# Routed expert layer: padded rows, zeroed token sums filled by adding scatters, and a tail on two engines

## The chip, the cores and the metric

The kernel runs on one core of one Trainium2 chip. The metric is the device time of one execution in microseconds. Three runs of the kernel before are shown: 502.8, 519.6 and 807.8 us, median 519.62. The profiled execution took 505.4 us.

## What is computed

One block of a decoder over 8 sequences of 256 tokens with 128 features. First a cross attention against a context of 1601 rows per sequence: each token takes the context row with the largest score, and these 256 rows are the memory of a 16-head attention with one shared key and value head. Then a feed-forward part over all 2048 tokens, which is the part that the change is about:

```python
logits = flat @ router_w.T + router_bias            # 2048 x 32 experts
topk_scores, topk_idx = top_k(softmax(logits), 4)   # 4 experts per token
topk_scores = topk_scores / topk_scores.sum(-1)
h = silu(einsum('nd,ehd->neh', flat, gate_w)) * einsum('nd,ehd->neh', flat, up_w)
expert_out = einsum('neh,edh->ned', h, down_w)
out = (sel * topk_scores[:, :, None]).sum(axis=1)   # sel: the rows of the 4 chosen experts
out = out + silu(flat @ sgate_w.T) * (flat @ sup_w.T) @ sdown_w.T
x = x + tanh(g_ffn) * out
```

Here flat is the layer norm of the attention's result, 128 features, and a hidden size of 128 per expert. The shared part (sgate, sup, sdown) has a hidden size of 512. All sizes are fixed, float32 throughout the feed-forward part.

## The kernel before

The attention is a software pipeline over the 8 sequences in five stages. Step c works on stage 0 of sequence c, stage 1 of sequence c-1, and so on, and each engine has its order of instructions written out by hand for a step (pe_step, act_step, dve_step, pool_step, sp_step). Step 10 (st.c == B + 2) and step 11 (B + 3) are the last two, with orders of their own. In step 10, SP issues the two shift rows of the last sequence (lines 294 and 295), that TensorE's exp products (line 472) need, then the writes and reads of the attention sums of sequence 6 (lines 245 to 251). TensorE computes the ranks of routing group 2 after eight of the exp products (line 619).

Routing is done in five groups of token tiles. VectorE finds the 4 best experts of each token, and the rank of each choice within its expert. From this comes pos_i, the row in a buffer in HBM, xs_scr, in which every expert has a region of its own. GpSimd scatters each token's row four times, once per choice (line 383, 64 indirect DMAs of 128 rows). Such a row has 130 words: 128 features, the row in y_tok to which the result goes, and the routing weight.

When all ranks are known, SP and ScalarE write 128 rows of padding behind each of the 32 regions (pads, line 1235; 20 on SP, 12 on ScalarE), seen as 16 pieces of 8 rows. VectorE makes the list of items: one item is 128 rows of one expert, 96 items in 48 pairs. SP loads the items' numbers, then the pairs' rows into a ring of 16 (line 1269).

For each pair, TensorE transposes the rows (pe_xs, line 1277), multiplies by gate and up of each item's expert (line 1303) and, two pairs later, by down (line 1329). ScalarE copies the transposed rows, does the silu (line 1312) and writes y times the routing weight into a ring of 8 (line 1339). VectorE copies the weights (line 1292) and multiplies silu by up (line 1320). GpSimd scatters each item's 128 result rows into y_tok in HBM, 2048 x 4 rows of 128 words, each row with a place of its own (line 1346). Padding rows point past its end and are dropped by the bounds check.

The shared expert is computed in four groups of 512 tokens, each in four chunks of 128 hidden units (two products each) and four down products. Groups 0 and 1 are done in steps 10 and 11, and the 16 units of groups 2 and 3 stand at fixed places between the pairs (LATE).

The tail: SP waits for all scatters, loads y_tok in 8 units of two token tiles, 512 KB each (line 1413). VectorE adds the four rows of each token and the shared part in three additions per unit (lines 1423, 1425, 1427). SP stores each unit (line 1417).

SP, ScalarE and GpSimd each issue DMAs in their own order. Those of SP and of ScalarE run on a hardware queue each, GpSimd's on a software queue.

Of the kernel before, what the change touches and what calls it, by code (L numbers as in the profile page):

```python
# [16 lines left out]
NT = B * L // 128  # L17
# [6 lines left out]
ROW = D + 2  # L24
# [6 lines left out]
LATE = {5 + 5 * i // 2: (2 + i // 8, i % 8) for i in range(16)}  # L31
# [26 lines left out]
def build(nc, x, ctx_rows, ctx_t, wq_t, wk_rep, wv_t, wc_t, kmask, g_xattn, g_ffn, table, dest, pad_rows, router_t, router_bias,  # L58
          gate_up_t, down_t, sgate_t, sup_t, sdown_t, out):
    ctx = ExitStack()  # L60
    with ctx:
# [16 lines left out]
        y_tok = nc.dram_tensor("y_tok", (B * L * K, D), F32).ap()  # L78
# [88 lines left out]
        tiles_i = sb("tiles_i", [128, E], U32)  # L167
        pad_row = sb("pad_row", [128, E], U32)
# [12 lines left out]
        pair_sum = wide[:, 4096:5120].rearrange("p (b t k d) -> p b t k d", b=2, t=2, k=2)  # L181
        counts = wide[:, 6144:6144 + 6 * (E + 1)].rearrange("p (c e) -> p c e", c=6)
        pad = wide[0:16, 2048:2048 + 8 * ROW]
# [203 lines left out]
        def pool_weights(pool, g):  # L387

            t0, n = GROUPS[g]
            if g == 0:  # L390
                pool.wait_ge(table_loaded, 32)
            if g >= POW_FROM:
# [553 lines left out]
        def dve_step(dve, st):  # L946
            if st.c == B + 2:
                dve_neg(dve, st)
# [72 lines left out]
        pad_loaded = sem("pad_loaded")  # L1021
# [8 lines left out]
        y_scattered = [sem(f"y_scattered{i}") for i in range(YRING)]  # L1030
        y_loaded = [sem(f"y_loaded{i}") for i in range(NT // 2)]
        summed, result_ready, out_stored = sem("summed"), sem("result_ready"), sem("out_stored")
# [144 lines left out]
        def pe_late_chunk(pe, n, c):  # L1177

            pe.wait_ge(sh_hid, SHC * n + c)
            if c == 0:  # L1180
                pe.wait_ge(sh_copied, 2)
                pe.wait_ge(shared_added, n)
            xs = x2_all[:, n * 512:(n + 1) * 512]
            nc.tensor.matmul(ring[:, 2], sgate_sb[:, c], xs, start=True, stop=True)
            nc.tensor.matmul(ring[:, 3], sup_sb[:, c], xs, start=True, stop=True).then_inc(sh_done, 1)  # L1185
# [43 lines left out]
        def pads(eng, engine, first, n):  # L1229
# [4 lines left out]
            for row in rows:  # L1234
                eng.dma_start(xs_scr[bass.ds(row, 128)].rearrange("(p r) n -> p (r n)", p=16), pad).then_inc(padded, 16)  # L1235
# [7 lines left out]
        def sp_items(sp):  # L1243

            sp.wait_ge(pad_loaded, 16)
            sp.dma_start(xs_scr[E * CAP:E * CAP + 128].rearrange("(p r) n -> p (r n)", p=16), pad).then_inc(dump_set, 16)
# [6 lines left out]
            pads(sp, mybir.EngineType.SP, 16, 4)  # L1253
# [6 lines left out]
            for q in range(PAIRS):  # L1260
# [3 lines left out]
                if old >= 0:  # L1264
                    sp.wait_ge(xs_done, old + 1)
                    sp.wait_ge(y_copied, 2 * (old + 1))
                    sp.wait_ge(y_scattered[old % YRING], 32 * (old // YRING + 1))
# [65 lines left out]
        def act_y(act, q):  # L1333

            act.wait_ge(y_done, q + 1)
            if q >= YRING:
                act.wait_ge(y_scattered[q % YRING], 32 * (q // YRING))
            for w in range(2):
                nc.scalar.activation(y_sb[:, q % YRING, w], lg[:, q % 2, 128 * w:128 * w + 128], ACT.Copy,  # L1339
                                     scale=xt[:, q % XRING, w, D + 1:D + 2]).then_inc(y_copied, 1)  # L1340

        def pool_y(pool, q):

            for w in range(2):
                pool.wait_ge(y_copied, 2 * q + w + 1)
                nc.gpsimd.indirect_dma_start(  # L1346
                    out=y_tok, out_offset=bass.IndirectOffsetOnAxis(ap=xt_u[:, q % XRING, w, D:D + 1], axis=0),
                    in_=y_sb[:, q % YRING, w], in_offset=None, bounds_check=B * L * K - 1, oob_is_err=False).then_inc(y_scattered[q % YRING], 16)

        def pe_items(pe):  # L1350

            pe.wait_ge(sh_copied, 2)
            pe.wait_ge(items_loaded, 32)
            for q in range(2):
                pe_xs(pe, q)
            for q in range(PAIRS + 2):
                if q % 4 == 2:
                    n = min(8, 2 * (PAIRS + 2 - q))
                    experts = item_values(mybir.EngineType.PE, 2 * (q - 2), n, 0)
# [179 lines left out]
```

## Time and profile before

| | |
|---|---|
| profiled execution | 505.4 us |
| its span | 503.3 us |
| runs shown | 502.8, 519.6, 807.8 us |
| first and last scatter of y | 359.2 and 482.5 us |
| busy: PE, DVE, ACT, POOL | 375.0, 293.4, 202.6, 240.8 us |
| mean granted TensorE clock | 0.79 of full speed |

PE is TensorE's matmuls, PEld its weight loads, DVE VectorE, ACT ScalarE, POOL GpSimd. SPq and ACTq are the instructions with which SP and ScalarE issue DMAs. A row of the timeline has its start and its length in us, engine, line, operation, output<-input, and in brackets the idle time of the engine ahead of it and what ended it. Tiles that share one allocation have one name: wide holds among others the y ring, the shared part and the padding; stacks the item rows' ring; gu_sb is also where the tail's rows are loaded; probs holds the copied weights and the hidden units.

### The profile page before, as it was taken

What the parts mean: (1) busy time and instruction counts of PE and PEld (TensorE: products, weight loads), DVE (VectorE), ACT (ScalarE), POOL (GpSimd) and SP (SyncE); (2) the same over time, 40 slices, a digit from 0 to 9 for tenths busy, and PEclk for the clock granted to TensorE, in tenths of its full rate; (3) what the DMA queues carried; (4) which work ended last, traced back from release to release, by engine and by line L of the source; (5) the groups of instructions that cost most, each with busy time, mean ns of one, the idle gap of its engine ahead of it and who ended that gap; (6) DMA issues with size and microseconds to landing.
All of it is one profiled execution on the core that took longest, in us unless ns stands there. A gap on an engine that the chain in (4) does not pass through costs nothing.

```text
span 503.3 us, 6780 instructions
## 1 busy us (share of the span) xinstructions
PE 375.0 (75%) x1848; PEld 206.0 (41%) x1848; DVE 293.4 (58%) x693; ACT 202.6 (40%) x489; POOL 240.8 (48%) x310
## 2 busy tenths in 40 slices
PE   0768889889988999787968983735999999982000
PEld 0333333334343243322314232405978978972000
DVE  1258696876888998989447546611344544440017
ACT  1313146435555265542334550211566666542000
POOL 1234424233142345644635477730377777777730
PEclk9957679795998599976565686957899999997555
DMA  7749563431424134241230231396543333321048
GB/s 206 221 152 231 170 168 106 91 107 31 78 90 92 38 103 105 62 98 37 48 75 27 75 76 57 64 126 94 128 112 86 100 92 99 82 71 43 2 134 283
DMA packets 40212, 51.06 MB, mean 101 GB/s; under 512 B 8966, under 2 KB 31634, under 8 KB 38896
## 3 DMA queue, kind: packets, MB, share of 16 engines
q1 hardware_dynamic: 29024, 32.06, 27.6%
q10 hardware_dynamic: 5520, 9.06, 6.6%
q0 software_dynamic: 5632, 9.53, 6.0%
q8 instruction: 15, 0.25, 0.2%
q14 instruction: 21, 0.17, 0.1%
HBM read 31.95 MB, written 17.47 MB: 98 GB/s over the span
## 4 chain that ended last, share of the span: by engine, by line
PE 47%; DVE 16%; DMA 10%; POOL 9%; SPq 6%; issue 6%; ACT 3%; ACTq 3%; POOLq 0%; DVEq 0%
PE ring L441 11%; PE ring L1303 7%; POOL y_tok L1346 6%; PE ring L451 5%; DMA att_den<-att_scr 4%; DVE row_max L863 4%; PE lg L472 3%; PE pv L486 3%; SPq L1235 3%; POOL xs_scr L383 3%; PE lg L1329 3%; DMA att_scr<-att_raw 2%; DVE att_den L914 2%; DMA y_tok<-wide,stacks 2%; PE ring L1185 1%
## 5 line engine op out<-in xcount | busy, mean ns | idle before, releaser
L1346 POOL DMA_INDIRECT y_tok<-wide,stacks x96 | 95.2, 992 | 55.2 <-ACT wide L1339 32.6
L863 DVE TENSOR_REDUCE row_max<-ring 128x2 f32<-128x512 f32 x128 | 84.4, 686 | 29.5 <-PE ring L451 28.2
L707 ACT ACTIVATE probs<-lg 128x512 f32<-128x512 f32 x112 | 63.2, 603 | 63.4 <-PE lg L472 60.6
L383 POOL DMA_INDIRECT xs_scr<-pay,pos_i x64 | 62.8, 981 | 25.4 <-issue 17.5
L441 PE MATMUL ring<-wide,q_t 128*128 128x400 f32 (+1 forms) x128 | 72.3, 700 | 1.9 <-ACT q_t L735 0.9
L451 PE MATMUL ring<-k_max,stacks 48*128 48x256 bf16 x256 | 56.2, 319 | 19.6 <-DVE row_max L863 19.3
L1303 PE MATMUL ring<-probs 128*128 128x128 f32 x384 | 53.6, 284 | 1.0 <-DVE probs L1320 0.9
L346 POOL DMA_INDIRECT mem<-in_ctx_rows,row_at x16 | 16.2, 1011 | 74.4 <-DVE row_at L851 73.8
L1303 PEld LDWEIGHTS ring<-probs 128*128 128x128 f32 x384 | 48.7, 199 | 3.4 <-issue 2.5
L451 PEld LDWEIGHTS ring<-k_max,stacks 48*128 48x128 bf16 x256 | 21.5, 104 | 67.0 <-DVE row_max L863 41.0
L699 ACT COPY wide<-ring 128x401 f32<-128x401 f32 (+1 forms) x64 | 31.4, 493 | 42.7 <-PE ring L441 39.2
L472 PE MATMUL lg<-stacks,k_exp 50*128 50x512 bf16 x112 | 44.7, 444 | 1.1 <-DMA stacks<-shift_lo 0.7
L1320 DVE TENSOR_TENSOR probs<-probs,ring 128x256 f32<-128x256 f32 x48 | 20.1, 418 | 40.9 <-ACT probs L1312 23.5
L486 PE MATMUL pv<-probs,v_aug 128*32 128x512 f32 x256 | 41.6, 781 | 0.0
L441 PEld LDWEIGHTS ring<-wide,q_t 128*128 128x128 f32 x128 | 28.2, 247 | 29.7 <-issue 14.3
L1339 ACT ACTIVATE wide<-lg,stacks 128x128 f32<-128x128 f32 x96 | 30.0, 364 | 24.3 <-DMA y_tok<-wide,stacks 16.1
L1329 PE MATMUL lg<-down_sb,probs 128*128 x192 | 30.5, 282 | 5.8 <-ACT wide L1339 5.7
L842 DVE MAX8 top<-wide 128x8 f32<-128x1601 f32 x16 | 29.0, 1815 | 7.0 <-ACT wide L699 7.0
L1329 PEld LDWEIGHTS lg<-down_sb,probs 128*128 128x128 f32 x192 | 26.3, 194 | 10.8 <-issue 10.7
L847 DVE FIND_INDEX8 top_at<-top,wide 128x8 uint32<-128x1601 f32 x16 | 29.1, 1820 | 0.0
L1292 DVE COPY probs<-gu_sb 128x256 f32 x96 | 26.0, 315 | 4.2 <-issue 2.9
L1312 ACT ACTIVATE probs<-ring 128x256 f32<-128x256 f32 x48 | 18.6, 387 | 13.6 <-PE ring L1303 13.2
(152 smaller groups left out, 493.2 us busy)
## 6 DMA issues: line engine op xcount, KB each, us to landing
wide<-in_ctx_t SPq DMA_DIRECT2D x8, 800.5 KB, 5.2
stacks<-xs_scr SPq DMA_DIRECT2D x96, 65.0 KB, 1.9
gu_sb<-in_gate_up_t ACTq DMA_DIRECT2D x4, 1024.0 KB, 7.7
gu_sb<-y_tok SPq DMA_DIRECT2D x8, 512.0 KB, 6.7
stacks<-stacks SPq DMA_DIRECT2D x8, 384.0 KB, 4.4
down_sb<-in_down_t ACTq DMA_DIRECT2D x4, 512.0 KB, 8.0
att_scr<-att_raw SPq DMA_DIRECT2D x32, 64.0 KB, 2.2
q_scr<-q_parts SPq DMA_DIRECT2D x24, 64.0 KB, 2.0
```

Source lines behind the costliest of these rows:

```text
L383: nc.gpsimd.indirect_dma_start(out=xs_scr, out_offset=bass.IndirectOffsetOnAxis(ap=pos_i[:, t, k:k + 1], axis=0), in_=pay[:, t % (RING * L ...
L441: nc.tensor.matmul(ring[:, i % 2, 0:CHUNK[c]], q_t[:, p, 128 * t:128 * t + 128], ctx_sb[:, p, CSTART[c]:CSTART[c] + CHUNK[c]], start=True, ...
L451: last = nc.tensor.matmul(ring[:, 2 + n % 2, 256 * w:256 * w + 256], q_max[:, p, h * L + 128 * t:h * L + 128 * t + 128], k_max[:, p], star ...
L472: nc.tensor.matmul(exp_bank(st, n), k_exp[:, p, 128 * j:128 * j + 128], q_exp[:, p, 512 * c:512 * c + 512], start=True, stop=True).then_in ...
L486: last = nc.tensor.matmul(pv[32 * g:32 * g + 32], v_aug[:, p, j], probs[:, j, 512 * c:512 * c + 512], start=(j == 0), stop=(j == LT - 1))
L699: nc.scalar.copy(score_sb[:, t, CSTART[c]:CSTART[c] + CHUNK[c]], ring[:, i % 2, 0:CHUNK[c]]).then_inc(score_copied, 1)
L707: nc.scalar.activation(probs[:, j, 512 * c:512 * c + 512], exp_bank(st, n), ACT.Exp, scale=DH ** -0.5).then_inc(exp_done, 1)
L863: nc.vector.tensor_reduce(row_max[:, p, t, 2 * hp:2 * hp + 2], ring[:, 2 + n % 2].rearrange("p (w m) -> p w m", w=2), AX.X, ALU.max).then_ ...
L1303: last = nc.tensor.matmul(ring[:, q % 2, 256 * w + 128 * c:256 * w + 128 * c + 128], w_item[:, q % 4, w, HID * c:HID * c + HID], xs_t[:, q ...
L1329: last = nc.tensor.matmul(lg[:, q % 2, 128 * w:128 * w + 128], hid[:, q % 2, w], down_sb[:, bass.ds(experts[w], 1)].rearrange("p o n -> p ...
L1339: nc.scalar.activation(y_sb[:, q % YRING, w], lg[:, q % 2, 128 * w:128 * w + 128], ACT.Copy, scale=xt[:, q % XRING, w, D + 1:D + 2]).then_ ...
L1346: nc.gpsimd.indirect_dma_start(out=y_tok, out_offset=bass.IndirectOffsetOnAxis(ap=xt_u[:, q % XRING, w, D:D + 1], axis=0), in_=y_sb[:, q % ...
```

## The change

Rows of xs_scr have 144 words (576 bytes), the last 14 of them zero. The padding is written as 128 rows, not as 16 pieces of 8 rows, 24 pads on SP and 8 on ScalarE. y_tok is replaced by three sums y_acc of 2048 + 128 rows. Each item's scatter adds its rows to one of them, in turn, at the token's row (padding rows add to the 128 rows behind), with a wait for the last scatter into the same sum. The sums are zeroed by three DMAs that SP issues in step 10. Three chunks of shared group 2 are done ahead of the items, and the other 13 units stand three pairs apart. The down product follows one pair behind instead of two. The tail loads three sums per unit on two queues, and GpSimd does two of the eight units.

```diff
-ROW = D + 2
+ROW = 144
-LATE = {5 + 5 * i // 2: (2 + i // 8, i % 8) for i in range(16)}
+EARLY = 3
+POOL_UNITS = (2, 5)
+DVE_UNITS = (0, 1, 3, 4, 6, 7)
+NACC = 3
+LATE = {4 + 3 * (i - EARLY): (2 + i // 8, i % 8) for i in range(EARLY, 16)}
-        y_tok = nc.dram_tensor("y_tok", (B * L * K, D), F32).ap()
+        y_acc = [nc.dram_tensor(f"y_acc{i}", (B * L + 128, D), F32).ap() for i in range(NACC)]
@@ sp_step, step B + 2, ahead of sp_shift
                 sp.dma_start(pad, pad_rows).then_inc(pad_loaded, 16)
+                sp.wait_ge(zero_set, 1)
+                for a in range(NACC):
+                    sp.dma_start(y_acc[a].rearrange("(p r) d -> p r d", p=128), zero.unsqueeze(1).broadcast_to([128, B * L // 128 + 1, D])).then_inc(acc_zeroed, 16)
@@ dve_step, step B + 2
+                dve.wait_ge(score_done, 8 * B)
+                nc.vector.memset(zero, 0.0).then_inc(zero_set, 1)
                 dve_neg(dve, st)
                 dve_shift_parts(dve, st)
@@ shared chunks ahead of the items
+        def pe_early_chunk(pe, c):
+            pe.wait_ge(sh_hid, SHC * 2 + max(c - 1, 0))
+            if c == 1:
+                pe.wait_ge(sh_copied, 2)
+            late_products(2, c, (2, 0)[c % 2])
@@ pads
-                eng.dma_start(xs_scr[bass.ds(row, 128)].rearrange("(p r) n -> p (r n)", p=16), pad).then_inc(padded, 16)
+                eng.dma_start(xs_scr[bass.ds(row, 128)], pad).then_inc(padded, 16)
@@ sp_items
-            pads(sp, mybir.EngineType.SP, 16, 4)
+            pads(sp, mybir.EngineType.SP, 16, 8)
@@ act_y
-                act.wait_ge(y_scattered[q % YRING], 32 * (q // YRING))
+                wait_added(act, q - YRING)
@@ pool_y
                 pool.wait_ge(y_copied, 2 * q + w + 1)
+                a, turn = (2 * q + w) % NACC, (2 * q + w) // NACC
+                if turn:
+                    pool.wait_ge(y_added[a], 16 * turn)
                 nc.gpsimd.indirect_dma_start(
-                    out=y_tok, out_offset=bass.IndirectOffsetOnAxis(ap=xt_u[:, q % XRING, w, D:D + 1], axis=0),
-                    in_=y_sb[:, q % YRING, w], in_offset=None, bounds_check=B * L * K - 1, oob_is_err=False).then_inc(y_scattered[q % YRING], 16)
+                    out=y_acc[a], out_offset=bass.IndirectOffsetOnAxis(ap=xt_u[:, q % XRING, w, D:D + 1], axis=0),
+                    in_=y_sb[:, q % YRING, w], in_offset=None, compute_op=ALU.add).then_inc(y_added[a], 16)
@@ pe_items
+            for c in range(EARLY):
+                pe_early_chunk(pe, c)
             pe.wait_ge(sh_copied, 2)
             pe.wait_ge(items_loaded, 32)
-            for q in range(2):
-                pe_xs(pe, q)
-            for q in range(PAIRS + 2):
+            pe_xs(pe, 0)
+            pe.wait_ge(sh_hid, SHC * 2 + 2)
+            for q in range(PAIRS + 1):
...
+                if q < PAIRS:
+                    pe_gate_up(pe, q)
+                if q == 0:
+                    pe_xs(pe, 1)
                 if q + 2 < PAIRS:
                     pe_xs(pe, q + 2)
-                if q < PAIRS:
-                    pe_gate_up(pe, q)
                 if q in LATE:
...
-                if q >= 2:
-                    at = (q - 2) % 4 * 2
-                    pe_down(pe, q - 2, experts[at:at + 2])
+                if q >= 1:
+                    at = (q - 1) % 4 * 2
+                    pe_down(pe, q - 1, experts[at:at + 2])
@@ sp_tail (act_tail loads the odd units and stores units 2 and 5)
+            for a in range(NACC):
+                sp.wait_ge(y_added[a], 16 * ITEMS // NACC)
+            for u in range(0, NT // 2, 2):
+                load_unit(sp, u)
...
+        def load_unit(eng, u):
+            for a in range(NACC):
+                rows = y_acc[a][0:B * L].rearrange("(t p) d -> p t d", p=128)
+                eng.dma_start(y_in[:, 2 * u:2 * u + 2, a], rows[:, 2 * u:2 * u + 2]).then_inc(y_loaded[u], 16)
@@ dve_sum (pool_sum is the same on GpSimd)
+            nc.vector.tensor_tensor(pair_sum[:, i % 2, :, 0], y[:, :, 0], y[:, :, 1], ALU.add).then_inc(summed, 1)
+            nc.vector.tensor_tensor(pair_sum[:, i % 2, :, 1], y[:, :, 2], shared[:, 2 * u:2 * u + 2], ALU.add).then_inc(summed, 1)
+            dve.wait_ge(summed, 2 * i + 2)
+            nc.vector.tensor_tensor(to, pair_sum[:, i % 2, :, 0], pair_sum[:, i % 2, :, 1], ALU.add).then_inc(result_ready, 1)
@@ block.gpsimd
+            nc.gpsimd.memset(pay[:, :, :, D + 2:ROW], 0.0).then_inc(pay_set, 1)
...
             run(pool, pool_step)
+            pool.wait_ge(acc_zeroed, 16 * NACC)
             for q in range(PAIRS):
                 pool_y(pool, q)
+            for i, u in enumerate(POOL_UNITS):
+                pool_sum(pool, i, u)
@@ block.scalar
-                    act_pads(act, 20, 8)
-                if c == 1:
-                    act_pads(act, 28, 4)
+                    act_pads(act, 24, 8)
```

## Rows read from the trace of the kernel before

**Rows 1.** The page's first part: busy us, share of the span, instructions.

```profile
PE 375.0 (75%) x1848; PEld 206.0 (41%) x1848; DVE 293.4 (58%) x693; ACT 202.6 (40%) x489; POOL 240.8 (48%) x310
```

**Rows 2.** Line 1346: durations (min/median/max ns), idle time before, landing.

```profile
L1346 POOL DMA_INDIRECT y_tok<-wide,stacks x96: 982/983/1099, 359.2 to 482.5; - x96
...
  issue: 22.6, 74
...
DMA to landing us min/median/max: 2.1/2.3/4.1
```

**Rows 3.** Chain of waits in order of time: start us, us, what.

```profile
358.25 0.89 PE ring L1303 x8
359.81 0.89 PE ring L1303 x8
...
362.26 0.86 PE ring L1184 x2
...
484.75 3.96 DMA gu_sb<-y_tok
```

**Rows 4.** Timelines of five engines, step 10, 274 to 306 us.

```profile
274.80 0.23 DVE L942 TENSOR_TENSOR logits<-misc,bias_sb 128x64 f32<-128x64 f32 x1 [0.30 <-PE misc L591]
...
276.69 0.56 SPq L294 DMA_DIRECT2D stacks<-shift_hi  x1
...
279.22 0.60 PE L472 MATMUL lg<-stacks,k_exp 50*128 50x512 bf16 x2 [0.30 <-DMA stacks<-shift_lo]
...
284.92 0.98 POOL L383 DMA_INDIRECT xs_scr<-pay,pos_i  x1 [4.79 <-DVE pos_i L1102]
...
304.66 0.96 POOL L383 DMA_INDIRECT xs_scr<-pay,pos_i  x1 [0.30 <-issue]
```

**Rows 5.** Timelines of SP, ACT and PE, pads to first item, 322 to 352 us.

```profile
322.42 8.87 SPq L1235 DMA_DIRECT2D xs_scr<-wide  x8
...
335.49 9.39 SPq L1235 DMA_DIRECT2D xs_scr<-wide  x12
346.88 8.72 SPq L1269 DMA_DIRECT2D stacks<-xs_scr  x16
...
323.00 10.33 ACTq L1235 DMA_DIRECT2D xs_scr<-wide  x8
...
334.81 2.08 PE L1145 MATMUL ring<-x_all,sgate_sb 128*128 128x512 f32 x2 [9.38 <-DVE stacks L1175]
...
349.50 0.42 PE L1277 MATMUL pv<-ident,stacks 128*128 128x128 f32 x2 [4.14 <-DMA stacks<-xs_scr]
...
351.95 1.92 PE L1303 MATMUL ring<-probs 128*128 128x128 f32 x8
```

**Rows 6.** Groups by line, 484 to 504 us: busy us, mean ns, idle before.

```profile
L1423 DVE TENSOR_TENSOR wide<-gu_sb 128x512 f32<-128x512 f32 x8 | 5.5, 685 | 31.1 <-DMA gu_sb<-y_tok 31.1
L1427 DVE TENSOR_TENSOR wide<-wide 128x256 f32<-128x256 f32 x8 | 3.4, 425 | 0.3
```

**Rows 7.** Timeline of ACT at the start, 4 to 9 us.

```profile
4.63 0.46 ACTq L1464 DMA_DIRECT2D x_in<-in_x  x1
5.11 3.53 ACTq L785 DMA_DIRECT2D tab<-in_table  x1
```

**Rows 8.** The page's sixth part, DMA issues: KB each, us to landing.

```profile
x_in<-in_x ACTq DMA_DIRECT2D x1, 896.0 KB, 8.2
```

**Rows 9.** Windows: stretch, us, busy by engine, granted clock, DMA share, GB/s.

```profile
275.00:284.00 9.00, 8.17 (x34) 2.10 (x35) 6.50 (x29) 4.94 (x11) 4.21 (x6) 0.69 0.30 68
...
322.00:347.00 25.00, 12.57 (x44) 7.47 (x43) 7.78 (x29) 3.08 (x5) 7.75 (x8) 0.73 0.83 108
...
360.00:430.00 70.00, 69.42 (x518) 60.10 (x517) 33.18 (x105) 44.27 (x135) 53.52 (x55) 1.00 0.39 100
...
489.00:494.00 5.00, 0.00 (x0) 0.00 (x0) 4.79 (x10) 0.00 (x0) 0.00 (x0) 0.50 1.05 405
```

**Rows 10.** Line 346, the gathers of memory rows: landing of the 16.

```profile
DMA to landing us min/median/max: 2.5/3.0/7.9
```

More of the change, by code:

```diff
@@ L181, in build @@
         pair_sum = wide[:, 4096:5120].rearrange("p (b t k d) -> p b t k d", b=2, t=2, k=2)
+        pool_pair = wide[:, 5120:6144].rearrange("p (b t k d) -> p b t k d", b=2, t=2, k=2)
         counts = wide[:, 6144:6144 + 6 * (E + 1)].rearrange("p (c e) -> p c e", c=6)
-        pad = wide[0:16, 2048:2048 + 8 * ROW]
+        pad = wide[:, 2048:2048 + ROW]
+        tiles_i = wide[:, 6368:6368 + E].bitcast(U32)
+        pad_row = wide[:, 2200:2200 + E].bitcast(U32)
+        zero = wide[:, 2304:2304 + D]
         y_sb = wide[:, 4096:6144].rearrange("p (b w n) -> p b w n", b=YRING, w=2)
@@ L1266, in sp_items @@
                     sp.wait_ge(y_copied, 2 * (old + 1))
-                    sp.wait_ge(y_scattered[old % YRING], 32 * (old // YRING + 1))
+                    wait_added(sp, old)
                 for w in range(2):
@@ L1390, in dve_items @@
                 dve_weights(dve, q, experts[2 * q:2 * q + 2])
+            dve_shared_add(dve, 0)
+            for c in range(EARLY):
+                dve_early_chunk(dve, c)
+            dve_shared_add(dve, 1)
             for q in range(PAIRS + 1):
@@ L1406, in sp_tail @@
         def sp_tail(sp):
-            for b in range(YRING):
-                sp.wait_ge(y_scattered[b], 32 * PAIRS // YRING)
+            for a in range(NACC):
+                sp.wait_ge(y_added[a], 16 * ITEMS // NACC)
             sp.wait_ge(weights_copied, PAIRS)
-            rows = y_tok.rearrange("(t p k) d -> p t (k d)", p=128, k=K)
-            for u in range(NT // 2):
-                sp.dma_start(y_in[:, 2 * u:2 * u + 2].rearrange("p t k d -> p t (k d)"), rows[:, 2 * u:2 * u + 2]).then_inc(y_loaded[u], 16)
@@ new lines, in pool_sum @@
+        def pool_sum(pool, i, u):
+            if i == 0:
+                pool.wait_ge(shared_added, 4)
+            pool.wait_ge(y_loaded[u], 16 * NACC)
+            y = y_in[:, 2 * u:2 * u + 2]
+            to = part_sum[:, 2 * u:2 * u + 2]
+            nc.gpsimd.tensor_tensor(pool_pair[:, i % 2, :, 0], y[:, :, 0], y[:, :, 1], ALU.add).then_inc(pool_summed, 1)
+            nc.gpsimd.tensor_tensor(pool_pair[:, i % 2, :, 1], y[:, :, 2], shared[:, 2 * u:2 * u + 2], ALU.add).then_inc(pool_summed, 1)
+            pool.wait_ge(pool_summed, 2 * i + 2)
+            nc.gpsimd.tensor_tensor(to, pool_pair[:, i % 2, :, 0], pool_pair[:, i % 2, :, 1], ALU.add).then_inc(pool_result, 1)
@@ L1492, in _ @@
             dve.wait_ge(shared_added, 4)
-            for u in range(NT // 2):
-                dve_sum(dve, u)
+            for i, u in enumerate(DVE_UNITS):
+                dve_sum(dve, i, u)
 def kernel(**inp):
```

90 lines of the change are left out of this document (56 added, 34 removed).

## The prediction

> **What bounds the kernel now.** I read the page first, then the chain of waits, then the timeline of the last 240 us engine by engine. The profiled execution took 505.4 us, span 503.3 and 2.1 around it; the three runs shown are 502.8, 519.6 and 807.8, so it stands 14 us below their median and near the lowest. All sums are made against 505.4. No engine is full over the span [rows 1], so the stages have to be read one by one.
>
> In the expert stage GpSimd is the bound. Its 96 scatters of y run from 359.2 to 482.5 us, 0.983 us each, and between two that wait for nothing stand 22.6 / 74 = 0.305 us of its sequencer: a distance of 1.288 us [rows 2]. TensorE's gate and up products of successive pairs of items start 1.56 us apart, 0.78 for each scatter [rows 3]. So in that stage only two things count: when the first scatter starts, and how far apart they are.
>
> Ahead of it the order is serial. At 276.69 us SP issues the shift rows of the last batch, at 279.22 TensorE's exp products start on them, the ranks of group 2 stand behind eight of these, GpSimd gets its positions at 284.92 and scatters without a pause until 305.6 [rows 4]. The last batch and its group follow; the pads are issued from 322.4 to 344.9, the first item loads at 346.88, and TensorE has its first item at 349.50 [rows 5].
>
> The end is 18.7 us: the last scatter has landed at 484.6, the first 512 KB has been loaded 4.0 us behind the issue at 484.75 [rows 3], VectorE sums eight units in 0.69 + 0.43 + 0.43 = 1.55 us each [rows 6], and a store follows.
>
> **The zeroing.** SP gets three writes of 2176 rows of 512 bytes, 3264 KB in all. They stand in its step 10 ahead of the shift rows, and wait for a memset that VectorE does at the head of its own step 10, behind the logits that end at 275.03 [rows 4]. The memset and three issues are little beside what they put into the queue. The nearest rows are the load of x, 896 KB in pieces of 512 bytes like these: it is issued at 4.63, and the DMA instruction behind it on the same queue, where an undisturbed one needs 0.46 us, is held for 3.53 us and free at 8.64 [rows 7, 8]. That is 4.0 us for 896 KB, and for 3.64 times as much 14.6 us. From 275.1 the queue is free at 289.7, where the shift rows were issued at 276.69: **+13.0 us**. Everything on SP behind them is moved as well: the writes and reads of the attention sums, for which VectorE waits. GpSimd's positions need the ranks, which stand behind the exp products on TensorE, so nothing covers it. Bounds: at the fastest rate of the trace, 405 GB/s in the tail [rows 9], 8.2 us and +6.6; at the rate of the pads, 108 GB/s at a DMA share of 0.83, so 130 [rows 9], 25.7 us and +24. I take the row that is alike in piece size.
>
> **The scatters that add.** A scatter now also waits until the one three before it, into the same sum, has landed. A plain one lands 2.3 us (2.1 to 4.1) from its start, its own 0.98 inside [rows 2]. Three at 1.288 take 3.86 us, so a plain scatter has 1.3 us to spare. What an adding one needs, no row shows. Lower end: the same 2.3 us; then the wait costs nothing, and the register move of the bounds check is gone too, which gives at best the distance of the scatters of x, 0.96 + 0.30 = 1.26 us [rows 4]: 95 x (1.26 - 1.288) = -2.7 us. Upper end: it reads the old rows as the gathers do (3.0 us [rows 10]) and then writes as the scatters do (2.3), one after the other, 5.3 us, with 0.3 to start again: 5.6 / 3 = 1.87 us, +55 us. No row is nearer to one end than to the other, since reading and writing of different rows may overlap or not; I take the middle, 3.8 us to land: (3.8 + 0.3) / 3 = 1.37 us, 95 x 0.08 = **+7.8 us**. A longer instruction on GpSimd would cost in the same place, and is held in that value. Behind a waiting scatter stand only scatters; ScalarE's y copies and through them TensorE are then held, which is free while GpSimd is behind anyway. The wait for the zeroed sums ahead of the first scatter is over some 50 us before it.
>
> The Trainium skill (Collectives: The Full Stack, section on the bandwidth ceiling) says that an add in the DMA engines needs two source reads per piece, which halves the rate where reading is the limit. The item stage has a DMA share of 0.39 [rows 9]; by the rule alone it stays far from full and the distance stays at 1.26 us, which is the first rival below.
>
> **Pads and first item.** 33 pads of 16 pieces of 4160 bytes become 33 of 128 pieces of 576. The old ones went out slowly, 8 in 8.87 us on SP and 8 in 10.33 on ScalarE, while 16 loads of 128 pieces of 520 bytes took 8.72, 0.545 each [rows 5]. So SP's first 8 take 4.4 us, the item rows 4.2 as now, the other 16 8.7: the last is out at 339.7 and the first load 2.0 later, at 341.7 instead of 346.88, -5.2. ScalarE's 8 end 5.9 us earlier, and the second shared group with them. But three shared chunks now stand on TensorE ahead of the first item: two double products of 2.08 us each at the clock of 334.8, so 12.5 us for three, or 5.2 at the 0.86 us of later ones [rows 3, 5]. The room is the 4.1 us of idle time before the first item and the 5.9. At the slow clock nothing is gained, at the fast one all: between 0 and -5.2 I take **-2**. Larger rows of x have the same number of pieces, and cost GpSimd nothing; the memset of their padding stands at the start, ahead of the queue's first wait.
>
> The first down product now stands behind one gate and up group less (1.92 us at that clock [rows 5]) and one transposed pair less (0.42 [rows 5]): **-2.3** (bounds -0.9, the group at the 0.89 of [rows 3], and -2.8, two transposed pairs). Moving 3 of 16 shared pieces out of the items and spreading the rest is free, since TensorE's 1.56 us a pair stay under GpSimd's 2.5.
>
> **The tail.** VectorE's six units of three operations at 0.43 are 6 x 1.35 = 8.1 us instead of 12.2, with GpSimd's two beside them: -4.1. Against it, each unit needs three loads of 128 KB in pieces of 512 bytes instead of one of 512 KB, so the first sum starts about 1 us later; and 3.1 MB at the rate of the item stage, 100 GB/s at share 0.39, so 256 [rows 9], need 12.3 us, as long as the sums needed before. **-2** (bounds -4.1 and +2).
>
> **Sum.** 505.4 + 13.0 + 7.8 - 2 - 2.3 - 2 = 519.9. I forecast **520 us**, 2.9% slower.
>
> **Rivals.**
> First, the adding scatter lands within 3.5 us, so GpSimd keeps 1.26 us. For it: the 1.3 us of slack. 505.4 + 13.0 - 2.7 - 2 - 2.3 - 2 = 509 us, no change within 2%.
> Second, read and write are serial, or GpSimd builds more per row: a distance of 1.5 to 1.87 us, +20 to +55, so 532 to 567 us. For it: a gather takes longer than a scatter (3.0 to 2.3) for as many bytes.
> Third, on the other side: the zero rows don't hold up the shift rows. For it: the 13 us rest on one load at the start, beside other loads, while the DMA engines have a share of only 0.30 here [rows 9]. With no delay, the plain distance and the gains at their upper bounds: 505.4 - 5.2 - 2.8 - 2.7 - 4.1 = 491 us. It decides if the shift rows land less than some 4 us later than now.
>
> **How the numbers follow.** The forecast's case 0.32, the first rival 0.31, the second 0.26, the third 0.11. Two per cent, about what a measurement of this kernel can tell from no change, is 10 us. Slower by over 2%: the second and nine tenths of the forecast's case, 0.55; within 2%: 0.34; faster: 0.11. The range 498 to 550 leaves out the worse half of the second rival (distances over 1.69 us) and the better half of the third; the forecast's own is 510 to 532.
>
> **What would show it.** Shift rows issued near 290 us, and exp products near 292. Distances of the adding scatters of 1.37 us, with idle time released by the DMA of the one three before; at 1.26 the first rival holds, and a longer instruction in place of a wait shows in its mean. The last pad out 5 us sooner behind its start, the first scatter 7.4 us behind the first item; VectorE waiting for loads between its units in the tail. The forecast falls if the shift rows are not held, or if the landing of an adding scatter is far from 3.8 us.

## The result, and the profile after

The changed kernel takes 566.75 us (median of 10 runs, 560.4 to 575.3), the kernel before 514.3 us (median of 10, 502.8 to 807.8). The ratio is 1.116 with a 95% interval of 1.109 to 1.123: 11.6% slower, where 2.9% was forecast. The medians are over all executions, the ratio compares those within 1.5% of the fastest of their kernel, and the profiled execution of the changed kernel, 570.0 us, is not among these. Both kernels scatter by some per cent from run to run, and in the traces below the stretch that differs most is the attention stage. So the account is made by stretches of single traces, each of which repeats better than the whole.

The profiled execution of the changed kernel has a span of 568.2 us, 64.9 more than that of before. The page's first part and the software queue's row (packets, MB, share of 16 engines), and of line 1390, GpSimd's adding scatter, the durations (min/median/max ns), what ended its idle time (us, times), and the landing:

```profile
PE 393.3 (69%) x1848; PEld 217.0 (38%) x1848; DVE 290.6 (51%) x688; ACT 199.8 (35%) x489; POOL 300.6 (53%) x317
...
q0 software_dynamic: 16384, 12.07, 15.7%
...
L1390 POOL DMA_INDIRECT y_acc<-wide,stacks x96: 1557/1562/1687, 367.1 to 545.0; - x96
...
  ACT wide L1375: 20.0, 14
  issue: 19.5, 64
  DMA y_acc<-wide,stacks: 5.5, 18
...
DMA to landing us min/median/max: 3.2/3.3/4.7
```

Beside [rows 2] one number explains most of the result: the instruction itself takes 1.562 us instead of 0.983. The distance from one scatter's start to the next is 177.9 / 95 = 1.873 us instead of 1.298. The wait for the scatter three before is nearly absent: 18 times GpSimd's idle time ends with it, 5.5 us in all, and 0.30 of each is the sequencer's usual time. GpSimd is busy 59.8 us longer in all [rows 1], its six additions in the tail included.

The start of step 10 on SP in the trace after (timeline: start, length), against [rows 4]:

```profile
281.79 7.29 SPq L309 DMA_DIRECT2D y_acc<-wide  x3
289.12 4.37 SPq L300 DMA_DIRECT2D stacks<-shift_hi  x1
293.54 1.37 SPq L301 DMA_DIRECT2D stacks<-shift_lo  x1
...
296.84 1.03 PE L482 MATMUL lg<-stacks,k_exp 50*128 50x512 bf16 x2 [10.83 <-DMA stacks<-shift_lo]
```

The shift rows stand behind the zero rows, as forecast: their first issue alone is held for 4.37 us instead of 0.56, and TensorE idles 10.83 us until they land.

Pads and first item in the same trace, against [rows 5] (SP and ACT issues, TensorE's first two of the early shared products, its first item and its first gate and up group):

```profile
340.16 3.99 SPq L1271 DMA_DIRECT2D xs_scr<-wide  x8
...
340.84 3.91 ACTq L1271 DMA_DIRECT2D xs_scr<-wide  x8
...
346.31 10.06 SPq L1271 DMA_DIRECT2D xs_scr<-wide  x16
357.80 17.52 SPq L1305 DMA_DIRECT2D stacks<-xs_scr  x31
...
355.83 1.02 PE L1201 MATMUL ring<-x_all,sgate_sb 128*128 128x512 f32 x2
356.69 1.02 PE L1202 MATMUL ring<-x_all,sup_sb 128*128 128x512 f32 x2
...
360.98 0.38 PE L1313 MATMUL pv<-ident,stacks 128*128 128x128 f32 x2
362.19 1.13 PE L1339 MATMUL ring<-probs 128*128 128x128 f32 x8 [0.82 <-ACT probs L1321]
```

Eight pads go out in 3.99 us instead of 8.87, the first load is issued 17.6 us behind the first pad instead of 24.5, and TensorE comes to its first item from the shared chunks without a pause. Their products start 0.86 us apart, and the gate and up group takes 1.13 us instead of 1.92. The granted clock is at full speed (2.4 GHz) from 355.8 to 367.1 us here; before, it was 0.65 of that in the mean from 349.5 to 359.2, after TensorE had idled 9.38 and 4.14 us [rows 5].

The tail in the same trace (VectorE's and GpSimd's additions), against [rows 6]:

```profile
548.42 6.35 SPq L1474 DMA_DIRECT2D gu_sb<-y_acc  x12
...
553.84 0.43 DVE L1497 TENSOR_TENSOR wide<-gu_sb 128x256 f32<-128x256 f32 x1 [41.40 <-DMA gu_sb<-y_acc]
...
556.70 0.72 POOL L1509 TENSOR_TENSOR wide<-gu_sb 128x256 f32<-128x256 f32 x1 [10.19 <-DMA gu_sb<-y_acc]
556.79 0.90 DVE L1497 TENSOR_TENSOR wide<-gu_sb 128x256 f32<-128x256 f32 x1 [0.60 <-DMA gu_sb<-y_acc]
```

VectorE starts 5.4 us behind the first load's issue instead of 4.1, and while GpSimd adds beside it, its operations take 0.9 us instead of 0.43. The end of the tail is told at e12.

All traces of this study, cut at four marks: the last logits on VectorE (start), the first exp products behind the shift rows, the first and the last scatter of y, and the end of the span. Microseconds.

| kernel | to logits | logits to exp | exp to first scatter | first to last | last to end |
|---|---|---|---|---|---|
| before | 274.8 | 4.4 | 80.0 | 123.3 | 20.8 |
| before again (e11) | 276.2 | 4.5 | 80.7 | 123.2 | 20.4 |
| after | 281.4 | 15.4 | 70.3 | 177.9 | 23.2 |
| e1 plain scatters | 275.6 | 15.5 | 70.5 | 126.2 | 24.7 |
| e2 two sums | 279.8 | 11.5 | 70.3 | 203.3 | 19.6 |
| e3 zeroing later | 273.4 | 4.6 | 70.5 | 177.5 | 23.1 |
| e4 without sums | 277.9 | 4.4 | 70.8 | 122.9 | 26.5 |
| e5 and VectorE alone | 282.3 | 4.5 | 71.4 | 122.9 | 21.5 |
| e8 and the old tail | 285.9 | 4.4 | 68.4 | 123.0 | 20.7 |
| e10 before, small pads | 273.8 | 4.5 | 74.8 | 123.2 | 22.1 |
| e12 e4, SP stores all | 282.4 | 4.5 | 69.4 | 123.6 | 26.2 |
| e6, e7, e13 (cut scatters) | 268.6 to 274.3 | 11.4 to 15.5 | 69.8 to 70.6 | 162.8, 177.7, 119.7 | 19.8 to 26.3 |

Even where the code of a stretch is the same, it differs by up to 3 us between traces: exp to first scatter is 68.4 to 71.4 us in e4, e5, e8 and e12; the tail is 20.4 to 22.1 us in the four traces with the old one, and 23.1 to 26.3 in the five with the changed one and whole rows (after, e1, e3, e6, e13). So a difference below 3 us counts only where several traces show it, as they do for the longer tail.

So the 64.9 us between the two profiled executions are 6.6 before step 10, where the change does nothing and kernels with the same attention lie between 268.6 and 285.9; +11.0 for the zeroing; -9.7 for pads, early chunks and order; +54.6 for the adding scatters; +2.4 for the tail.

### The profile page after: what moved, and what is told of

Its sections match the earlier page's. It is cut to its first block, busy times and chain, and to the rows that moved or that the text cites. A ratio compares the mean times of both kernels' runs of the same rounds, so it can differ in the third digit from the quotient of the medians.

```text
span 568.2 us, 6830 instructions
## 1 busy us (share of the span) xinstructions
PE 393.3 (69%) x1848; PEld 217.0 (38%) x1848; DVE 290.6 (51%) x688; ACT 199.8 (35%) x489; POOL 300.6 (53%) x317
## 3 DMA queue, kind: packets, MB, share of 16 engines
q0 software_dynamic: 16384, 12.07, 15.7%
## 4 chain that ended last, share of the span: by engine, by line
PE 30%; DMA 22%; POOL 17%; DVE 13%; issue 8%; SPq 3%; ACTq 3%; ACT 3%; POOLq 0%; DVEq 0%
DMA y_acc<-wide,stacks 14%; POOL y_acc L1390 13%; PE ring L451 9%; PE ring L461 4%; DMA att_den<-att_scr 3%; PE lg L482 3%; DVE row_max L873 3%; PE pv L496 3%; POOL xs_scr L392 3%; DVE att_den L924 2%; DMA att_scr<-att_raw 2%; PE ring L1166 2%; SPq L309 1%; DMA mem<-in_ctx_rows,row_at 1%; PE misc L583 1%
## 5 line engine op out<-in xcount | busy, mean ns | idle before, releaser
L1390 POOL DMA_INDIRECT y_acc<-wide,stacks x96 | 150.4, 1567 | 45.0 <-ACT wide L1375 20.0
L461 PE MATMUL ring<-k_max,stacks 48*128 48x256 bf16 x256 | 58.8, 332 | 20.3 <-DVE row_max L873 19.1
L1365 PE MATMUL lg<-down_sb,probs 128*128 x192 | 35.5, 313 | 38.6 <-DVE probs L1356 38.5
L1339 PE MATMUL ring<-probs 128*128 128x128 f32 x384 | 58.6, 302 | 2.5 <-issue 1.3
L1339 PEld LDWEIGHTS ring<-probs 128*128 128x128 f32 x384 | 53.6, 216 | 4.0 <-issue 3.3
L482 PE MATMUL lg<-stacks,k_exp 50*128 50x512 bf16 x112 | 46.8, 466 | 11.6 <-DMA stacks<-shift_lo 10.8
L1365 PEld LDWEIGHTS lg<-down_sb,probs 128*128 128x128 f32 x192 | 28.4, 211 | 47.6 <-issue 47.6
L1497 DVE TENSOR_TENSOR wide<-gu_sb 128x256 f32<-128x256 f32 x6 | 3.5, 587 | 42.0 <-DMA gu_sb<-y_acc 42.0
```

The lines of the kernel that those rows point to most:

```text
L461: last = nc.tensor.matmul(ring[:, 2 + n % 2, 256 * w:256 * w + 256], q_max[:, p, h * L + 128 * t:h * L + 128 * t + 128], k_max[:, p], star ...
L482: nc.tensor.matmul(exp_bank(st, n), k_exp[:, p, 128 * j:128 * j + 128], q_exp[:, p, 512 * c:512 * c + 512], start=True, stop=True).then_in ...
L1339: last = nc.tensor.matmul(ring[:, q % 2, 256 * w + 128 * c:256 * w + 128 * c + 128], w_item[:, q % 4, w, HID * c:HID * c + HID], xs_t[:, q ...
L1365: last = nc.tensor.matmul(lg[:, q % 2, 128 * w:128 * w + 128], hid[:, q % 2, w], down_sb[:, bass.ds(experts[w], 1)].rearrange("p o n -> p ...
L1390: nc.gpsimd.indirect_dma_start(out=y_acc[a], out_offset=bass.IndirectOffsetOnAxis(ap=xt_u[:, q % XRING, w, D:D + 1], axis=0), in_=y_sb[:, ...
```

## The experiments

Two theories stood after the result. A: GpSimd's instruction itself is longer when it adds, and this alone sets the distance. B: the length comes from waiting, for the scatter three before or for rows and rings that collide.

**e1, the add taken out.**

```diff
-                    in_=y_sb[:, q % YRING, w], in_offset=None, compute_op=ALU.add).then_inc(y_added[a], 16)
+                    in_=y_sb[:, q % YRING, w], in_offset=None).then_inc(y_added[a], 16)
```

> The changed kernel with the add taken out of GpSimd's scatters: same sums, rows, turns and waits, but the rows overwrite each other, so the output is not the sum. If the price is the adding instruction itself (1.562 us against 0.983), it falls to 0.96 us, the distance to 1.26, and the time by 95 x 0.61 = 57 us to about 509. If the price is the wait for the scatter three before, or the rows that collide in three small sums, the distance stays above 1.5 us and the time above 530.

It takes 515.7 us, 1.014 of the kernel before [1.001, 1.027], where about 509 was expected. Line 1390 in its trace:

```profile
L1390 POOL DMA_INDIRECT y_acc<-wide,stacks x96: 952/958/1060, 361.6 to 487.8; - x96
...
  DMA y_acc<-wide,stacks: 19.7, 52
```

The instruction is back at 0.958 us, with the same rows, sums and waits. First to last is 126.2 us, 51.7 less than with the add: A holds. Yet the distance is 1.328 and not 1.26. Here the wait for the scatter three before ends GpSimd's idle time 52 times, but mostly at the sequencer's usual 0.30 us. What it costs lies in nine pauses of 0.44 to 1.74 us, together 5.9 us more than nine times 0.30, of which six are put down to that wait and three to ScalarE; e4 and the kernel before, which don't wait for a scatter, have no pause over 0.4 us. So now and then a landing is later than the 1.3 us of slack in the forecast allow. This trace has no landings, so how late stays open. Three of the pauses:

```profile
402.74 0.96 POOL L1390 DMA_INDIRECT y_acc<-wide,stacks  x1 [1.09 <-DMA y_acc<-wide,stacks]
...
406.68 0.97 POOL L1390 DMA_INDIRECT y_acc<-wide,stacks  x1 [0.44 <-DMA y_acc<-wide,stacks]
...
419.02 0.96 POOL L1390 DMA_INDIRECT y_acc<-wide,stacks  x1 [1.28 <-DMA y_acc<-wide,stacks]
```

**e2, two sums instead of three** (GpSimd's sums of the tail are shortened in the same way).

```diff
-NACC = 3
+NACC = 2
...
-            nc.vector.tensor_tensor(pair_sum[:, i % 2, :, 1], y[:, :, 2], shared[:, 2 * u:2 * u + 2], ALU.add).then_inc(summed, 1)
-            dve.wait_ge(summed, 2 * i + 2)
-            nc.vector.tensor_tensor(to, pair_sum[:, i % 2, :, 0], pair_sum[:, i % 2, :, 1], ALU.add).then_inc(result_ready, 1)
+            dve.wait_ge(summed, i + 1)
+            nc.vector.tensor_tensor(to, pair_sum[:, i % 2, :, 0], shared[:, 2 * u:2 * u + 2], ALU.add).then_inc(result_ready, 1)
```

> The changed kernel with two sums instead of three: the wait is for the scatter two before, the tail loads 2 MB instead of 3 and adds twice instead of three times, SP zeroes 2.2 MB. If the instruction is the price, two distances of 1.865 are 3.73 us and a scatter has landed after 3.3 and 0.3 to start again, so the distance stays at 1.87 and the smaller zeroing (-4) and tail (-3) make it some 7 us faster. If the wait is the price, the distance grows by half, to about 2.8 us, and the time by 85 us.

It takes 584.0 us, 1.138 [1.123, 1.152]. The timeline of GpSimd in the middle of the stage:

```profile
457.68 1.56 POOL L1390 DMA_INDIRECT y_acc<-wide,stacks  x1 [0.64 <-issue]
459.54 1.56 POOL L1390 DMA_INDIRECT y_acc<-wide,stacks  x1 [0.30 <-ACT wide L1375]
462.09 1.56 POOL L1390 DMA_INDIRECT y_acc<-wide,stacks  x1 [0.99 <-DMA y_acc<-wide,stacks]
463.96 1.56 POOL L1390 DMA_INDIRECT y_acc<-wide,stacks  x1 [0.30 <-ACT wide L1375]
```

The instruction is unchanged at 1.56, but the distance grows to 203.3 / 95 = 2.14 us: my expectation missed. Two scatters into one sum start 4.28 us apart in the mean, while the landing is again 3.3 us in the median (3.2 to 4.9). So from the median landing to the next start into the same sum pass about 1.0 us, not the 0.3 that I had put. The trace has the landing of 48 of the 96 scatters; where the next one into the same sum starts after a pause, it starts 0.73 us behind that landing in 16 of 17 cases, and the rest of the 1.0 is landings later than the median. It is neither theory's number: the wait binds with two sums (4.3 against 3.73), and not with three (4.3 against 5.6). The two small gains came as expected: logits to exp 11.5 instead of 15.4, tail 19.6 instead of 23.2.

**e6, e7 and e13: what the instruction's length depends on.** One execution each. Half of the rows with the add (e6), half of each row with the add (e7), half of the rows without the add (e13):

```diff
-                    out=y_acc[a], out_offset=bass.IndirectOffsetOnAxis(ap=xt_u[:, q % XRING, w, D:D + 1], axis=0),
-                    in_=y_sb[:, q % YRING, w], in_offset=None, compute_op=ALU.add).then_inc(y_added[a], 16)
+                    out=y_acc[a], out_offset=bass.IndirectOffsetOnAxis(ap=xt_u[0:64, q % XRING, w, D:D + 1], axis=0),
+                    in_=y_sb[0:64, q % YRING, w], in_offset=None, compute_op=ALU.add).then_inc(y_added[a], 16)   # e6
+                    in_=y_sb[:, q % YRING, w, 0:D // 2], in_offset=None, compute_op=ALU.add).then_inc(y_added[a], 16)   # e7, sums of 64 words
+                    in_=y_sb[0:64, q % YRING, w], in_offset=None).then_inc(y_added[a], 16)   # e13, rows 0 to 63 as e6
```

> The changed kernel with adding scatters of 64 rows of 128 words: half of the rows is left out of the sums. Plain scatters take 0.96 us and adding ones 1.562 for 128 rows, with 32 and about 144 packets each. If the price is a packet of its own for every row, the adding instruction loses 64 packets of 5.4 ns and half of the plain work, and takes between 0.8 and 1.2 us. If it is a fixed price of the adding mode, it stays above 1.3 us.

> The changed kernel with adding scatters of 128 rows of 64 words: half of each row is left out, sums of 256 byte rows. If the price is per row, the instruction stays at 1.56 us and the distance at 1.87. If it is per byte that is read and added, it falls to about 1.26 us.

> The changed kernel with plain scatters of 64 rows into the three sums: half of the rows and the add are left out. Adding ones take 1.403 us for 64 rows and 1.562 for 128, so 2.5 ns a row on 1.244. If the price of adding is fixed, the plain instruction falls by the same 0.16, from 0.958 to 0.80 us. If it falls by more, to 0.65 or less, part of the price is in the rows.

Line 1390 and the software queue in the traces of e6, e7 and e13:

```profile
L1390 POOL DMA_INDIRECT y_acc<-wide,stacks x96: 1399/1403/1495, 359.5 to 522.3; - x96
...
q0 software_dynamic: 10240, 8.92, 11.1%
```

```profile
L1390 POOL DMA_INDIRECT y_acc<-wide,stacks x96: 1557/1562/1678, 350.5 to 528.2; - x96
...
q0 software_dynamic: 16384, 8.92, 13.4%
```

```profile
L1390 POOL DMA_INDIRECT y_acc<-wide,stacks x96: 891/897/1014, 358.1 to 477.8; - x96
...
q0 software_dynamic: 5632, 8.92, 6.0%
```

Bytes don't matter (e7, 1.562 us for half of them). Rows do, a little: with the add (1.562 - 1.403) / 64 = 2.5 ns a row on 1.24 us, without it (0.958 - 0.897) / 64 = 1.0 ns a row on 0.84. Of the 0.60 us that the add costs for 128 rows, 0.40 are a fixed price of the instruction and 0.20 lie in the rows, if the line through the two sizes holds down to none. e6's 1.403 us and e7's 1.562 are what was expected of a price that bytes don't change and most of which is fixed; e13's 0.897 lies above both values that were expected (0.80 and 0.65 or less), so the plain scatter loses even less with half of its rows. The packets do go up: 5632 for 176 indirect DMAs are 32 each; 16384 leave (16384 - 80 x 32) / 96 = 144 for an adding one, 128 + 16, and e6's 10240 leave 80, 64 + 16. By these counts each adding row is a packet of its own. The DMA engines carry that lightly (15.7% of their time).

The single times, 551.5, 550.5 and 504.0 us, follow the distances of 1.71, 1.87 and 1.26 us.

**e3, the zero writes moved.**

```diff
@@ sp_step, step B + 2
-                sp.wait_ge(zero_set, 1)
-                for a in range(NACC):
-                    sp.dma_start(y_acc[a]..., zero...).then_inc(acc_zeroed, 16)
@@ sp_step, at its end
+            if st.c == B + 3:
+                sp.wait_ge(zero_set, 1)
+                for a in range(NACC):
+                    sp.dma_start(y_acc[a]..., zero...).then_inc(acc_zeroed, 16)
```

> The changed kernel with the three zero writes moved on SP from step 10 to the end of step 11, behind the last attention rows. If they held the shift rows, these land about 2 us behind their issue again and the time falls by some 11 us (forecast 13). If the queue would have been slow there anyway, nothing changes. The pads, 20 us behind, should not meet them; if they do, 2 to 5 us of it are given back.

It takes 558.7 us, 1.100 [1.084, 1.116], 8 us below the changed kernel's median; what the edit moves is read from the stretches. The timeline of SP and TensorE in its trace:

```profile
275.32 0.56 SPq L300 DMA_DIRECT2D stacks<-shift_hi  x1
...
299.82 0.51 SPq L257 DMA_DIRECT2D att_den<-att_scr  x1
300.37 9.76 SPq L316 DMA_DIRECT2D y_acc<-wide  x3
...
277.90 0.64 PE L483 MATMUL lg<-stacks,k_exp 50*128 50x512 bf16 x2
```

Logits to exp falls from 15.4 to 4.6 us, and the next stretch stays at 70.5: the 11 us are gone and none is given back. The writes themselves are no faster at the new place (10.3 us to land in the median, 9.8 before the move). They stand where SP's queue has a gap.

**e4, the other three parts without the sums.** Plain scatters into y_tok with the bounds check, no zeroing, one load of 512 KB per unit; all else as changed.

```diff
-                nc.gpsimd.indirect_dma_start(out=y_acc[a], ..., compute_op=ALU.add).then_inc(y_added[a], 16)
+                nc.gpsimd.indirect_dma_start(out=y_tok, ..., bounds_check=B * L * K - 1, oob_is_err=False).then_inc(y_scattered[q % YRING], 16)
```

> The changed kernel without its sums: y rows go to a place of their own with plain scatters and no zeroing, as before the change, but with the 576 byte rows, the new pads, the shared chunks ahead of the items, the shorter order of pairs, and the tail loaded from two queues and summed on two engines. By the trace after, pads and first item give -9.7 us beside the kernel before, the tail between -3 and +2: 492 to 498 us where the kernel before is at 505. If the gain between exp products and first scatter came with the clock and not with the pads, it is within 3 us of the kernel before.

It takes 504.1 us, 0.988 [0.974, 1.001], where 492 to 498 was expected; by its time it is not told from the kernel before. The stretch from exp to first scatter has the whole gain, 70.8 us, and the stage is back at 122.9. But the tail is 26.5 us instead of 20.8. The timelines of GpSimd and VectorE there:

```profile
486.38 1.39 POOL L1500 TENSOR_TENSOR wide<-gu_sb 128x512 f32<-128x512 f32 x1 [9.26 <-DMA gu_sb<-y_tok]
486.75 1.57 DVE L1487 TENSOR_TENSOR wide<-gu_sb 128x512 f32<-128x512 f32 x1
487.85 1.06 POOL L1502 TENSOR_TENSOR wide<-wide 128x256 f32<-128x256 f32 x1
488.36 0.83 DVE L1489 TENSOR_TENSOR wide<-wide 128x256 f32<-128x256 f32 x1
```

VectorE's 0.69 and 0.43 us [rows 6] become 1.57 and 0.83 while GpSimd adds. The two units that GpSimd takes over cost VectorE what they would have cost it alone: its six units take 13.0 us from first to last here, its eight 12.3 before. By these rows GpSimd's additions hold VectorE's up; what GpSimd's would take alone no run shows. The Trainium skill (SBUF — State Buffer, Who interferes with whom) says that a VectorE instruction with two inputs in SBUF contends with a GpSimd instruction that reads SBUF, and that the one that comes second is held until the other is done. The trace agrees: GpSimd's first addition ends at 487.77 us, and VectorE's, which started 0.37 us behind it, ends 0.55 us after that, where it takes 0.69 alone.

But this is the smaller part of e4's longer tail. Of the 5.7 us, 1.0 pass before the first sum, 0.7 in the sums, and 3.9 behind the last one; the last part is told at e12.

**e5 and e8, the tail on VectorE.** e5 is e4 with all eight units summed by VectorE, loaded from two queues and all stored by SP (its edit against e4 is shown); e8 has SP load all units as well, which is the old tail.

```diff
-POOL_UNITS = (2, 5)
-DVE_UNITS = (0, 1, 3, 4, 6, 7)
+POOL_UNITS = ()
+DVE_UNITS = (0, 1, 2, 3, 4, 5, 6, 7)
```

> The kernel without the sums (as the run before this one, with plain scatters, small pads, early chunks, shorter order), still loaded and stored from two queues but with VectorE summing all eight units. In the trace of that run VectorE's operations took 0.83 and 1.6 us instead of 0.43 and 0.69 while GpSimd's stood beside them. If the two engines hold each other up, VectorE is back at 1.52 us a unit and ends at the same place as with two engines: the same time within 1 us. If GpSimd's help is real, this run is 3 us slower.

> The same with the tail as it was before the change: SP loads and stores all units, VectorE sums all. If the pads and the order are all that is gained, this is the fastest of the set, 7 to 9 us below the kernel before. If the load from two queues helps, it is 1 to 3 us slower than the run with two queues and one engine.

e5 takes 498.6 us, 0.981 [0.973, 0.989]; e8 502.7, 0.983 [0.973, 0.993]. Both intervals lie below 1, though whether the gain is 2% stays open, and the two are not told apart from each other. Their tails in the traces are 21.5 and 20.7 us: the load from two queues gives nothing, and without GpSimd's sums 5 us of e4's tail are gone. That missed my expectation for e5, which had the same time as e4 if the engines hold each other up and 3 us more if not. VectorE's first addition there:

```profile
488.11 0.69 DVE L1487 TENSOR_TENSOR wide<-gu_sb 128x512 f32<-128x512 f32 x1 [29.15 <-DMA gu_sb<-y_tok]
```

It is back at 0.69 us, and eight units take 12.3 us. e5 has the lowest median of the study.

**e12, the stores of e4 all on SP** (edit against e4).

```diff
-            for i, u in enumerate(DVE_UNITS):
-                sp.wait_ge(result_ready, i + 1)
+            for u in range(NT // 2):
+                if u in DVE_UNITS:
+                    sp.wait_ge(result_ready, DVE_UNITS.index(u) + 1)
+                else:
+                    sp.wait_ge(pool_result, POOL_UNITS.index(u) + 1)
                 store_unit(sp, u)
```

> The kernel without sums and with the sums of the tail on two engines, but every unit stored by SP, in order; ScalarE only loads. In seven traces in which GpSimd sums and ScalarE stores, the span goes on for 3.4 to 7.2 us behind the issue of the last store, in those without both for 2.2. If ScalarE's stores make that difference, it is 2.2 here. If GpSimd's sums do, it stays above 3.4. VectorE's operations beside GpSimd's stay at 0.83 and 1.6 us in both cases.

One run, 508.0 us with a span of 506.1. The stores' row, and VectorE beside GpSimd:

```profile
L1472 SPq DMA_DIRECT2D out<-wide x8: 372/378/469, 488.7 to 500.0; - x8
...
490.39 1.44 DVE L1487 TENSOR_TENSOR wide<-gu_sb 128x512 f32<-128x512 f32 x1 [0.23 <-DMA gu_sb<-y_tok]
```

The last store is issued at 500.0 and the span ends 6.1 us behind it; with the sums on VectorE alone it is 2.2 (before, e5 and e8). So the later end goes with GpSimd's sums and not with ScalarE's stores. What fills those microseconds is the DRAIN, the instruction with which GpSimd's sequencer closes the program. Its rows (duration in ns, start in us) in the traces before, e5, after, e4 and e12:

```profile
L61 POOLq DRAIN  x1: 24653/24653/24653, 468.0 to 468.0; - x1
```

```profile
L65 POOLq DRAIN  x1: 24655/24655/24655, 466.6 to 466.6; - x1
```

```profile
L65 POOLq DRAIN  x1: 7037/7037/7037, 560.9 to 560.9; - x1
```

```profile
L65 POOLq DRAIN  x1: 10057/10057/10057, 492.3 to 492.3; - x1
```

```profile
L65 POOLq DRAIN  x1: 10055/10055/10055, 495.8 to 495.8; - x1
```

In the last three it begins with GpSimd's last addition and ends at 567.9, 502.4 and 505.9 us, 0.2 us ahead of the end of the span, when the last store has landed 1.8 to 4.1 us before. In the first two it is over at 492.7 and 491.3 us, with VectorE still adding. All nine traces with GpSimd's sums end this way, four with a DRAIN of 7.0 us and five with one of 10.1. Why it takes so long, and why there are two lengths, stays open.

**e10, the kernel before with small pads, and e11, the kernel before again.**

```diff
-        pad = wide[0:16, 2048:2048 + 8 * ROW]
+        pad = wide[:, 2048:2048 + ROW]
...
-                eng.dma_start(xs_scr[bass.ds(row, 128)].rearrange("(p r) n -> p (r n)", p=16), pad).then_inc(padded, 16)
+                eng.dma_start(xs_scr[bass.ds(row, 128)], pad).then_inc(padded, 16)
```

> The kernel before with one edit: the padding goes out as 128 pieces of 520 bytes for each region, 20 pads on SP and 12 on ScalarE as before; rows stay 520 bytes. If the shape of the pieces is what made the pads slow, the first 8 on SP take about 4.0 us instead of 8.87, the first load comes 5 to 7 us sooner behind the first pad, and the time falls by about as much. If it is the 64-byte multiple of the row, they take near 8 us still and nothing changes.

> The kernel before, unchanged, for a second trace. The logits that open step 10's waits ended at 275.0 us in its first trace and between 268.8 and 286.1 in seven traces of kernels that have the same attention. If that is the granted clock of each execution, this trace differs from the first one by some us there as well, and behind it the stretches repeat: 84.4 us from the logits to the first scatter of y, 123.3 to the last, 20.8 to the end, each within 2 us.

SP's pads and first loads in e10's trace:

```profile
321.93 3.99 SPq L1235 DMA_DIRECT2D xs_scr<-wide  x8
328.21 6.93 SPq L1235 DMA_DIRECT2D xs_scr<-wide  x12
341.43 32.44 SPq L1269 DMA_DIRECT2D stacks<-xs_scr  x46
```

Eight pads in 3.99 us with rows of 520 bytes: the shape of the pieces made them slow, not the width of the row. The number of pieces (16 or 128), their size and the partitions that they come from change together here, and no run takes them apart. First pad to first load is 19.5 us instead of 24.5, and exp to first scatter falls by 5.2 of the 9.7. The median of 12 runs is 504.3 us against 509.1 of 17 runs of the kernel before, and the runs overlap (496.8 to 510.5, 494.4 to 521.1), so the times alone show no gain. e11 repeats every stretch of the first trace within 0.8 us behind the logits, and differs from it by 1.4 us ahead of them.

## Why the prediction was wrong, step by step

**The bound of the stage: right.** GpSimd's scatters set the expert stage: the stage is their distance times 95 in every trace, and the time follows it.

**The distance of the adding scatters: wrong, and by itself the miss.** The prediction put 1.37 us and +7.8; it is 1.873 and +54.6. The failed step is where the cost was looked for. It was worked out from the landing, with the sentence that a longer instruction "would cost in the same place, and is held in that value". But these are two limits of which the larger counts: a third of landing plus restart, (3.3 + 1.0) / 3 = 1.43 us (1.34 with the 0.73 us of e2's pauses), and the instruction plus the sequencer, 1.562 + 0.305 = 1.867 us. The second was never priced, though [rows 2] show it as the limit of the kernel before. The landing was forecast too high, if anything: 3.8, measured 3.3, of which 1.7 lie behind the instruction against 1.3 for a plain scatter. The end of the range, 1.87, had the right value for a wrong reason, as e1 and e7 show. The second rival named the mechanism as well, a GpSimd that builds more per row, with a chance of 0.26; two thirds of the surcharge turned out to be per instruction. The range was cut in the middle of that rival, and so missed 566.75.

The Trainium skill's rule on two source reads (Collectives: The Full Stack, section on the bandwidth ceiling) speaks of the rate where reading is the limit. The DMA engines' share was 0.53 over the stage in the trace after, and half of the bytes left the distance where it was (e7), so that limit was not reached; the case that the rule stood for, a distance of 1.26 us, did not come.

**The zeroing: right.** Forecast +13.0, measured +11.0, and e3 takes exactly that away. The row of another load with pieces of 512 bytes [rows 7, 8] gave the size well, and that nothing covers it held too.

**Pads and first item: right in kind, too small.** Forecast -2 and -2.3, measured -6.1 to the first item and -3.6 from there to the first scatter, both beyond their bounds of -5.2 and -2.8. The pads alone give -5.2 (e10), with the first items as slow as before (granted clock 0.66 from 344.0 to 353.1 us). What was mis-sized is the clock: the gain was put low because three shared chunks at 2.08 us a double product would have filled the gap. They ran at 0.86, and behind them the first items ran at that clock too, as the rows above show. No run has the early chunks without the shorter order, so the remaining -4.5 is not divided between them.

**The tail: wrong in sign.** Forecast -2, measured +2.4 in the trace after; with plain scatters e4 has +5.7. Two steps failed. The first is "GpSimd's two beside them": VectorE's operations double while GpSimd's run, and its six units take 10.4 us instead of the 8.1 of the forecast, -1.8 instead of -4.1. The second is what was put at nothing: GpSimd's DRAIN keeps the span open 1.6 us longer behind the last sum (3.9 in e4), and the last adding scatter lands 1.2 us later behind its start. That VectorE starts later behind the loads was right (5.4 us instead of 4.1), but the piece size is not shown as the cause: e5, with 512 KB units from two queues, has 4.7, and e4 5.1.

**The wait of three sums** was costed at nothing if the landing is short. For plain scatters it costs some 6 us (e1), in a few pauses behind late landings, and a restart after a landing takes 0.73 us and not 0.3 (e2). Under the longer instruction it is hidden.

## What to carry to other kernels

When one engine's instruction is the limit of a stage, price a new form of that instruction on the engine first, and its landing second. If no row shows the form, the case that the instruction grows deserves its own place in the sum, since it multiplies by the count. Before large writes go into a queue, look at what is next in that queue and who waits for it: moved to a gap, the same 3.3 MB cost nothing. Two engines adding from the same memory at the same time may be no faster than one. And work given to an engine at the very end also moves the DRAIN with which that engine closes, so look at which engine's last row ends the span.

## What the runs showed of the hardware that I had not expected

- An adding scatter of 128 rows occupies GpSimd for 1.562 us against 0.958 for a plain one. Of the surcharge, by 64 and 128 rows, 0.40 us are fixed and 1.5 ns come with each row; bytes cost nothing (1.562 us with 256-byte rows as well). Each row becomes a packet of its own: 144 packets instead of 32.
- From the recorded landing of one scatter to the start of a next one that waited for it pass 0.73 us (e2, 16 of 17 cases).
- A pad of 66 KB in 16 pieces holds the issuing queue for 1.1 us, in 128 pieces for 0.5 us (8 in 8.87 and in 3.99 us), with the same row width; pieces, their size and partitions change together.
- VectorE's addition of 128x512 takes 0.69 us alone and 1.57 beside GpSimd's of the same kind, that of 128x256 0.43 and 0.83.
- GpSimd's closing DRAIN lasts 7.0 or 10.1 us from the start of its last addition. With it the span ends 3.4 to 7.2 us behind the last store's issue, without GpSimd's sums 2.2.
